# The small operations of five layer norms on GpSimd in place of VectorE, with other places for the side work

**Profile.** The page is one execution under the profiler, slowest core; times in us unless marked ns, Lnnn a source line. Parts: engine busy times, 40 slices in busy tenths (PEclk is TensorE's granted clock), DMA queues, the critical chain, the costliest instruction groups (busy, mean ns, idle before and its releaser), DMA issues. The chain is left out here.

```text
span 6265.4 us, 79937 instructions
## 1 busy us (share of the span) xinstructions
PE 4489.1 (72%) x21853; PEld 2872.4 (46%) x21900; DVE 4807.9 (77%) x6052; ACT 4183.9 (67%) x7079; POOL 4688.4 (75%) x2442
## 2 busy tenths in 40 slices
PE   7576677776777777677777777777677777777566
PEld 4244354444444444354444445444454444445444
DVE  5477787877878778787877878788787877878784
ACT  4566676677776767677666766767766666766562
POOL 0477778778877878777787877877777787877893
PEclk8787898988989889898988889889898988889787
DMA  3111111111111111111111111111111111111110
GB/s 121 36 46 44 46 53 46 53 42 43 62 47 44 46 64 42 45 52 47 55 42 51 55 47 42 57 55 42 43 54 44 55 42 58 50 45 45 39 45 28
DMA packets 152786, 308.71 MB, mean 49 GB/s; under 512 B 20870, under 2 KB 58310, under 8 KB 149926
## 3 DMA queue, kind: packets, MB, share of 16 engines
q1 hardware_dynamic: 152278, 302.80, 15.0%
HBM read 285.90 MB, written 16.84 MB: 48 GB/s over the span
## 5 line engine op out<-in xcount | busy, mean ns | idle before, releaser
L786 POOL TENSOR_TENSOR arena_m<-bS,arena_m 128x1024 f32<-128x1024 f32 x1024 | 2429.0, 2383 | 400.6 <-PE psum L1598 349.2
L1296 DVE TENSOR_TENSOR_SCAN arena_m<-psum,arena_m 128x512 f32<-128x512 f32 x2048 | 2441.3, 1208 | 85.2 <-POOL arena_m L786 33.6
L1598 PE MATMUL psum<-ident,arena_m 128*128 128x128 f32 x8192 | 1426.2, 309 | 1020.4 <-ACT hc L1025 762.6
L1598 PEld LDWEIGHTS psum<-ident,arena_m 128*128 128x128 f32 x8192 | 1066.9, 158 | 1662.2 <-issue 889.8
L1017 ACT ACTIVATE psum<-arena_m,Aneg 128x512 f32<-128x512 f32 x2048 | 1400.2, 693 | 520.9 <-DVE arena_m L1296 508.2
L797 POOL TENSOR_TENSOR arena_m<-arena_m,hc 128x1024 f32<-128x1024 f32 x512 | 1213.6, 2370 | 307.3 <-ACT hc L1025 306.5
L1307 DVE SCALAR_TENSOR_TENSOR arena_m<-psum,Ct,arena_m 128x512 f32<-128x512 f32 x1024 | 751.8, 734 | 395.8 <-PE psum L1598 392.2
L1025 ACT ACTIVATE hc<-psum,Ct 128x512 f32<-128x512 f32 x1024 | 697.0, 681 | 62.3 <-PE psum L1598 61.5
L886 ACT ACTIVATE arena_a<-psum 128x512 f32<-128x512 f32 (+3 forms) x1024 | 386.4, 441 | 412.5 <-PE psum L1411 368.7
L1411 PE MATMUL psum<-arena_a 64*128 64x512 f32 (+3 forms) x2048 | 464.4, 559 | 190.9 <-ACT arena_a L886 78.2
L1487 PE MATMUL psum<-wB,arena_a 128*128 128x352 f32 x1024 | 396.4, 519 | 26.4 <-ACT arena_m L992 24.4
(11 more groups left out here) (150 smaller groups left out, 7096.5 us busy)
## 6 DMA issues: line engine op xcount, KB each, us to landing
bS<-brow SPq DMA_DIRECT2D x512, 256.0 KB, 3.3
wB<-kept_B SPq DMA_DIRECT2D x16, 1408.0 KB, 6.2
wU<-kept_U SPq DMA_DIRECT2D x32, 512.0 KB, 5.8
wO<-kept_O SPq DMA_DIRECT2D x32, 512.0 KB, 5.4
wU<-kept_Z SPq DMA_DIRECT2D x32, 512.0 KB, 5.7
wA<-kept_A SPq DMA_DIRECT2D x16, 768.0 KB, 6.0
wB<-kept_B SPq DMA_DIRECT2D x16, 768.0 KB, 4.2
wA<-kept_A SPq DMA_DIRECT2D x16, 640.0 KB, 4.0
```

The costliest lines, as they stand in the source:

```text
L786: pool.tensor_tensor(hb[s % HBS][:, two, :], bS[:, s % 2, :].unsqueeze(1).to_broadcast([P, 2, T]), du[r][:, two, :], ALU.mult).then_inc(m_ ...
L1296: dve.tensor_tensor_scan(v, EB[j % EBS], v, 0.0, ALU.mult, ALU.add).then_inc(m_scan.sem, 1)
L1598: ins = pe.transpose(HT[i % 2][:, m * P:(m + 1) * P], hb[s % HBS][:, m, i * P:(i + 1) * P], ident[:, :])
```

**Starting point.**

| What | Value |
|---|---|
| median time of three runs | 6269.05 us |
| time of the profiled execution | 6267.12 us |
| span of the profiled execution | 6265.4 us |
| mean granted TensorE clock | 0.864 of full speed |
| VectorE busy | 4807.9 us (77%), 6052 instructions |
| GpSimd busy | 4688.4 us (75%), 2442 instructions |
| TensorE matmul busy | 4489.1 us (72%), 21853 instructions |
| ScalarE busy | 4183.9 us (67%), 7079 instructions |

**Task.**

```python
def _layernorm(x, axis=-1, eps=1e-05):
    m = jnp.mean(x, axis=axis, keepdims=True)
    v = jnp.var(x, axis=axis, keepdims=True)
    return (x - m) / jnp.sqrt(v + eps)
...
    x = x + _L0_attn_ref(_layernorm(x, axis=-1), ...)
    x = x + _L0_ffn_ref(_layernorm(x, axis=-1), ...)
    x = x + _L1_attn_ref(_layernorm(x, axis=-1), ...)
    x = x + _L1_ffn_ref(_layernorm(x, axis=-1), ...)
```

**Modification.** The four operations of `norm` and the addition of epsilon leave VectorE. GpSimd gets seven operations in their place, each after the one before it. ScalarE's logarithm takes epsilon as its bias, from a small tile that GpSimd fills at the start. TensorE and ScalarE get one wait each in the projection of the step sizes. The table of places is another one for nearly all side work; the rows of the norms and of GpSimd's masks and stream are shown.

```diff
...
-        r0 = mv[:, :, :, 1]
-        nq, rstd = lnv, ve
+        r0, nq, rstd = lnv, mv[:, :, :, 1], ve
...
-        ln_stat = [signal(f"ln_stat{n}", 2 * NT + 1) for n in range(5)]
+        ln_stat = [signal(f"ln_stat{n}", 2 * NT) for n in range(5)]
         ln_root = [signal(f"ln_root{n}", 2) for n in range(5)]
-        ln_scale = [signal(f"ln_scale{n}", 4) for n in range(5)]
+        ln_scale = [signal(f"ln_scale{n}", 7) for n in range(5)]
...
-        row("a_mask", None, 1, POOL=[10, 17, 17, 19, 19, 26, 28, 29, 39, 39, 40, 40, 44, 48, 48, 48])
+        row("a_mask", None, 1, POOL=[14, 16, 18, 19, 19, 26, 28, 28, 33, 34, 38, 38, 43, 47, 48, 48])
-        row("q_norm", None, -1, ACT=[67], DVE=[29])
-        row("f_norm", None, 1, ACT=[59], DVE=[58])
+        row("q_norm", None, -1, ACT=[64], POOL=[47])
+        row("f_norm", None, 1, ACT=[59], POOL=[57])
-        row("m_norm2", None, 1, ACT=[88], DVE=[87])
-        row("m_x", None, 1, POOL=[89])
-        row("m_norm3", None, 1, ACT=[91.4], DVE=[91])
+        row("m_norm2", None, 1, ACT=[88.2], POOL=[86])
+        row("m_norm3", None, 1, ACT=[91], POOL=[91])
-        row("a_norm", None, 2, ACT=[118], DVE=[117])
+        row("m_x", None, 1, POOL=[95])
+        row("a_norm", None, 2, ACT=[119], POOL=[118])
...
+            pool.memset(epscol[:, :], EPS).then_inc(eps_set.sem, 1)
...
+            def norm(n, b):
+
+                rt, o = ln_root[n], ln_scale[n]
+                pool.wait_ge(*ln_stat[n].by(b, 2 * NT))
+                apart(pool)
+                pool.tensor_scalar(ve[:, n, :], mv[:, n, :, 1], EPS, None, ALU.add).then_inc(o.sem, 1)
+                pool.wait_ge(*rt.by(b, 2))
+                pool.wait_ge(*o.by(b, 1))
+                pool.tensor_tensor(nq[:, n], r0[:, n, :], r0[:, n, :], ALU.mult).then_inc(o.sem, 1)
+                pool.wait_ge(*o.by(b, 2))
+                pool.tensor_tensor(nq[:, n], nq[:, n], ve[:, n, :], ALU.mult).then_inc(o.sem, 1)
+                pool.wait_ge(*o.by(b, 3))
+                apart(pool)
+                pool.tensor_scalar(nq[:, n], nq[:, n], -0.5, 1.5, ALU.mult, ALU.add).then_inc(o.sem, 1)
+                pool.wait_ge(*o.by(b, 4))
+                pool.tensor_tensor(rstd[:, n, :], nq[:, n], r0[:, n, :], ALU.mult).then_inc(o.sem, 1)
+                pool.wait_ge(*o.by(b, 5))
+                pool.tensor_tensor(shift[:, n, :], mv[:, n, :, 0], rstd[:, n, :], ALU.mult).then_inc(o.sem, 1)
+                pool.wait_ge(*o.by(b, 6))
+                apart(pool)
+                pool.tensor_scalar(shift[:, n, :], shift[:, n, :], -1.0, None, ALU.mult).then_inc(o.sem, 1)
+
+            work = {"a_norm": lambda b, _, k: norm(0, b), "f_norm": lambda b, _, k: norm(1, b), "m_norm2": lambda b, _, k: norm(2, b),
+                    "m_norm3": lambda b, _, k: norm(3, b), "q_norm": lambda b, _, k: norm(4, b), "a_mask": causal_mask, "q_quant": fp4_input, "q_htail": fp4_hidden, "m_x": stream, "p_dt": softplus_sum}
...
-                act.wait_ge(*ln_stat[n].by(b, 2 * NT + 1))
-                act.activation(lnv[:, n, :], ve[:, n, :], ACT.Ln).then_inc(ln_root[n].sem, 1)
+                act.wait_ge(*ln_stat[n].by(b, 2 * NT))
+                act.activation(lnv[:, n, :], mv[:, n, :, 1], ACT.Ln, bias=epscol[:, 0:1]).then_inc(ln_root[n].sem, 1)
...
-                act.wait_ge(*ln_scale[n].by(b, 4))
+                act.wait_ge(*ln_scale[n].by(b, 7))
...
+                act.wait_ge(*m_ct_ps.by(moved(b, r - 1), 2 - r))
...
-                dve.wait_ge(*st.by(b, 2 * NT))
-                dve.tensor_scalar(ve[:, n, :], mv[:, n, :, 1], EPS, None, ALU.add).then_inc(st.sem, 1)
-
-            def norm(n, b):
-
-                rt, o = ln_root[n], ln_scale[n]
-                dve.wait_ge(*rt.by(b, 2))
-                dve.scalar_tensor_tensor(nq[:, n, :], r0[:, n], -0.5, r0[:, n], ALU.mult, ALU.mult).then_inc(o.sem, 1)
-                dve.wait_ge(*o.by(b, 1))
-                dve.tensor_tensor(nq[:, n, :], nq[:, n, :], ve[:, n, :], ALU.mult).then_inc(o.sem, 1)
-                dve.wait_ge(*o.by(b, 2))
-                dve.scalar_tensor_tensor(rstd[:, n, :], nq[:, n, :], 1.5, r0[:, n], ALU.add, ALU.mult).then_inc(o.sem, 1)
-                dve.wait_ge(*o.by(b, 3))
-                dve.scalar_tensor_tensor(shift[:, n, :], mv[:, n, :, 0], -1.0, rstd[:, n, :], ALU.mult, ALU.mult).then_inc(o.sem, 1)
...
+                pe.wait_ge(*m_xd.by(b, r + 1))
...
```

More of the change, by code:

```diff
@@ L97, in block_kernel @@
         epsrow = sb("epsrow", [P, 1])
+        epscol = sb("epscol", [P, 1])
         qmask = sb("qmask", [P, G])
@@ L210, in block_kernel @@
         const_set = signal("const_set")
+        eps_set = signal("eps_set")
         zero_set = signal("zero_set")
@@ L281, in row @@
                     PLAN[eng][int(j)].append((j, piece, r, ahead, k))
-        row("d_turn", 1, -1, PE=[3.1, 3.2, 9.1, 9.2])
-        row("i_turn", 0, 0, PE=[3, 4, 9, 10], ACT=[3, 6, 10, 10])
-        row("d_gate", 1, -1, DVE=[6, 7, 9, 9])
+        row("d_turn", 1, -1, PE=[3, 5, 9, 9])
+        row("i_turn", 0, 0, PE=[3, 6, 8.1, 9], ACT=[4, 8, 9, 10])
+        row("d_gate", 1, -1, DVE=[5, 7, 9, 9])
         row("a_score", None, 1,
-            PE=[8, 8, 10, 10, 11.1, 11.2, 12.1, 13, 14, 14, 15, 15, 17.1, 19, 20, 20, 21.1, 21.2, 24, 24, 25, 25, 26, 26, 27, 28, 30.2, 31, 31, 31, 33, 33, 33, 34, 35.1, 36, 38.1, 38.2, 39.1, 40, 41, 41, 43, 43, 44, 44, 46, 46],
-            ACT=[8, 8, 11, 11, 12, 12, 14, 14.2, 15, 16, 16, 17, 20, 20, 21, 21, 22.1, 22.2, 24, 24, 25, 25, 27.1, 27.2, 30, 30, 31.1, 31.2, 32, 33, 34, 34, 35, 36, 37.1, 37.2, 40.1, 40.2, 41, 41, 42, 42, 44, 44, 45, 45, 48, 48])
@@ L289, in block_kernel @@
-        row("d_out", 1, -1, PE=[10, 11, 11.3, 12], DVE=[12, 14])
-        row("a_mask", None, 1, POOL=[10, 17, 17, 19, 19, 26, 28, 29, 39, 39, 40, 40, 44, 48, 48, 48])
[L291 to L296, removed]
@@ L297, in block_kernel @@
-        row("p_silu", 1, 0, ACT=[23])
-        row("q_norm", None, -1, ACT=[67], DVE=[29])
[L299 to L305, removed]
@@ L306, in block_kernel @@
-        row("a_wo", None, 1, PE=[53, 56], DVE=[55, 57])
-        row("z_silu", 0, 0, ACT=[55])
-        row("f_stat", None, 1, ACT=[58], DVE=[56, 57, 57])
-        row("f_norm", None, 1, ACT=[59], DVE=[58])
[L310 to L314, removed]
@@ L315, in block_kernel @@
-        row("i_turn", 1, 0, PE=[70, 70.1, 73, 74], ACT=[71, 72, 74, 74])
-        row("d_gate", 0, 0, DVE=[70, 70, 74, 74])
-        row("f_up", None, 1, PE=[71, 72, 74, 74, 75, 76.1], DVE=[73, 73, 75, 75, 78, 79])
-        row("f_silu", None, 1, ACT=[72.1, 74])
[L319 to L322, removed]
@@ L323, in block_kernel @@
-        row("z_in", 1, 0, PE=[84, 84, 85, 86], ACT=[87, 87, 88.2, 91.2])
-        row("m_norm2", None, 1, ACT=[88], DVE=[87])
-        row("q_gate", None, -1, PE=[89, 89, 94, 96, 101.1, 102, 106, 107.1], ACT=[88.1, 91.1, 95, 97, 102, 103, 108, 110])
-        row("m_stat3", None, 1, ACT=[91], DVE=[88, 88, 90])
-        row("m_x", None, 1, POOL=[89])
-        row("q_up", None, -1, PE=[91, 93, 97, 98.1, 103, 104.1, 107, 110.1], DVE=[92, 93, 98, 100, 104, 105, 109, 111])
-        row("q_silu", None, -1, ACT=[91.3, 97, 103, 110])
@@ L330, in block_kernel @@
-        row("m_norm3", None, 1, ACT=[91.4], DVE=[91])
-        row("m_turn", None, 1, PE=[93, 93], ACT=[93, 94])
-        row("q_hquant", None, -1,
[L333 to L344, removed]
@@ L345, in block_kernel @@
-        row("a_norm", None, 2, ACT=[118], DVE=[117])
[L346 to L366, removed]
+            PE=[8, 8.2, 10, 10.2, 11.1, 11.2, 12, 13, 14, 14, 15, 16, 17.1, 19.1, 20, 20, 22, 22, 22, 24, 25, 25, 26, 26, 29.1, 29.2, 30, 30, 30, 31, 32.1, 32.2, 34, 34, 37, 37, 38.1, 38.2, 39.1, 40, 41, 41, 43.1, 43.2, 44, 44, 46, 46],
@@ new lines, in block_kernel @@
+            ACT=[8, 8, 11, 11, 12, 12, 13, 14.1, 15, 16, 17, 17, 20.1, 20.2, 21, 21, 22.1, 22.2, 24, 24, 25, 26, 28, 28, 30, 30, 31, 32, 33, 33, 34, 34, 35.1, 37, 37.2, 37.3, 40.1, 40.2, 41, 41, 42, 42, 44, 44, 45, 45, 48, 49])
+        row("d_out", 1, -1, PE=[9, 10.1, 10.3, 11], DVE=[11, 12])
+        row("p_in", 1, 0, PE=[13, 16, 17, 21], ACT=[14, 18, 18, 22])
+        row("a_mask", None, 1, POOL=[14, 16, 18, 19, 19, 26, 28, 28, 33, 34, 38, 38, 43, 47, 48, 48])
+        row("p_conv", 1, 0, DVE=[15, 15, 15, 18, 18, 18, 19, 19, 19, 22, 22, 22])
@@ new lines, in block_kernel @@
+        row("a_weigh", None, 1, PE=[19, 29, 39, 49])
+        row("a_qmask", None, 1, ACT=[19, 19, 27, 35])
+        row("a_sums", None, 1, PE=[27, 32, 43, 51], ACT=[20, 30, 43, 51], DVE=[28, 33, 42, 51])
+        row("p_silu", 1, 0, ACT=[23])
+        row("q_stat", None, -1, ACT=[42], DVE=[25, 28, 38])
+        row("p_x", 1, 0, PE=[28, 28], ACT=[29])
+        row("p_rows", 1, 0, SP=[31])
+        row("p_c", 1, 0, PE=[32.3], DVE=[35])
+        row("p_dt", 1, 0, PE=[36, 38, 41, 45], ACT=[37.1, 40, 43, 45], DVE=[37, 40, 43, 45], POOL=[39, 42, 44, 51])
@@ new lines, in block_kernel @@
```

(79 more changed lines are left out.)

**Effect.** The kernel now needs 1.5% less time.

The change took 6167.15 us, the median of four runs (6164.77 to 6183.23 us), against 6264.05 us for the kernel before (four runs; the 6269.05 us of the forecast are the median of the first three). The ratio is 0.9851 with a 95% interval of 0.9829 to 0.9873, so the kernel became 97 us, or 1.5%, faster.

The account below looks back on a forecast made before the run. The prediction took the loop alternating VectorE scans with GpSimd products as the bound, side work filling its gaps. Its terms, 6269 - 150 + 55, gave about 6174 us; it forecast 6175 us, range 6070 to 6285 us.

Parts of the forecast that it names:

- The held operations: Norms' five small VectorE operations: 354 us together, about 64 needed, other 290 waiting for GpSimd; 150 us on the path.
- the share of 150 us: Somewhat under half of VectorE's 354 us lay on the path; the rest fell into idle time or was not urgent.
- What GpSimd pays: GpSimd's seven dependent operations per norm, 0.25 us each with handover: 1.7 us per norm, 140 us in all, 55 felt.
- The moved places: New places of side work, and two added waits, counted as nothing, uncertain by 50 us.
- The other side: GpSimd stands in norms for ScalarE's roots, delaying products: 240 us lost against 150, 6330 us; slower by over 0.2%: 0.20.

**Why the prediction was right.**

**The main cause.** The norms' small operations on VectorE, with ScalarE's wait for their result, cost the kernel before 144 us: with the small operations left out on all engines and the places kept, it took 6119.7 us in place of 6263.7. GpSimd's seven operations per norm, with the waits for them, cost 56 us in the places of the change: with them left out there, the time is 6111.2 us, and the change took 6167.15. Old and new places are 8 us apart when nobody does these operations. The gain of 97 us is 144 less 56 plus 8.

**The held operations: right.** The forecast read 290 of VectorE's 354 us as waiting for GpSimd, and 150 us of the 354 as lying on the path. The whole trace before bears out the first: 201 of the 400 small operations on VectorE took over 0.3 us, up to 2.30 us, and every one ended within 0.03 us after a GpSimd operation's end, which none of the other 199 did. Their time above 0.16 us each adds up to 290 us. Scans, which have an operand in PSUM, took 1.15 to 1.23 us throughout, beside GpSimd's products too. The Trainium skill, SBUF — State Buffer, section "Who interferes with whom", says that a VectorE operation with two inputs in SBUF contends with a GpSimd operation that reads SBUF, that a `tensor_scalar` can contend through its two-port modes, and that the one issued second blocks fully. The trace agrees for both kinds: of the four operations with two inputs 143 of 320 were held, of the addition of epsilon, a `tensor_scalar`, 58 of 80. That the ends coincide is shown; that a port is the reason rests on that page.

The 144 us measured, with an interval of 135 to 155 us, bear out the second; the share of 150 us was an estimate with no row of its own, so that it came this close is partly luck. Where the time went shows in the norm ahead of the first feed-forward block, the one that the forecast looked at. In the timelines of VectorE, GpSimd and ScalarE of the kernel before, three held operations in a row keep both the next scan (L1296) and ScalarE's application (L851, idle 6.68 us before it) waiting:

```profile
2998.79 2.27 DVE L1139 TENSOR_TENSOR lnv<-lnv,ve 128x4 f32<-128x4 f32 x1
3001.09 2.26 DVE L1141 SCALAR_TENSOR_TENSOR ve<-lnv,mv 128x4 f32<-128x4 f32 x1
3003.39 2.26 DVE L1143 SCALAR_TENSOR_TENSOR shift<-mv,ve 128x4 f32<-128x4 f32 x1
3005.57 1.21 DVE L1296 TENSOR_TENSOR_SCAN arena_m<-psum,arena_m 128x512 f32<-128x512 f32 x1
...
3003.30 2.33 POOL L786 TENSOR_TENSOR arena_m<-bS,arena_m 128x1024 f32<-128x1024 f32 x1
...
3005.68 2.07 ACT L851 ACTIVATE arena_a<-xA,shift,ve 128x256 f32<-128x256 f32 x4 [6.68 <-DVE shift L1143]
```

By the starts of the scans, the stretch from the 57th to the 65th scan of a period, where this norm lies, took 23.2 to 23.3 us before and 16.0 to 16.5 us with the small operations left out: 7 of the 9 us that a sequence lost. The norm of the last block, between the 25th and the 41st scan, has two operations held for 4.2 us in the sequence looked at, but ScalarE hardly waits for it, and there the two kernels took 48.9 and 48.5 us (medians). So a hold was paid where ScalarE stood for its result as well. Whether the held scans or ScalarE's standing cost the time, no run separates. The runs point to ScalarE: with the operations moved to GpSimd in VectorE's old slots, VectorE has none of them left, but ScalarE's waits for its norms stayed at 175.1 us against 174.7, and the kernel was not faster, at 6301.4 us. In the change these waits are 41.4 us.

**What GpSimd pays: right in sum, by other terms.** The forecast gave 1.7 us per norm, 140 us in all, of which 55 us would be felt. One norm takes 2.2 us from its first operation to the end of its last, where neither statistics nor root were waited for: the operations are 0.19 to 0.23 us, as estimated near 0.2, but each starts 0.1 to 0.2 us after the end of the one before it, and the forecast had 0.25 us for both. In the change, the busy time of the seven and the idle time ahead of the five later ones add up to 167 us, and GpSimd also stands 200 us for statistics and roots. The time felt was 56 us, ScalarE's wait for the result included, so most of this was not paid; that it fell into time in which GpSimd would have stood idle in any case is likely, but not shown.

**The moved places: wrong.** The forecast counted them as nothing, uncertain by 50 us. That is so only without the small operations (8 us). With them the places decide whether the change wins: the same GpSimd operations in VectorE's slots, with all else where it was before, took 6301.4 us, slower than before, and VectorE's operations in the new places took 6398.5 us. New places were worth 134 us to GpSimd's norms. The sum came out because the places of the change keep GpSimd's part at 56 us; in those of before it was 182 us. The forecast gave no reason for the smaller price, so that the sum came out is luck in this term.

**Which place.** The norm of the attention. In the slot that VectorE had for it, it stands on GpSimd behind six operations of 1.27 us, and ScalarE, in order, waits 8.75 us for it in the sequence looked at; in 16 sequences that would be 140 us, most of the 175 us that it waits for norms there. Put one slot earlier, ahead of them, with nothing else changed, the time fell from 6301.4 to 6204.5 us. Conversely, with those operations put ahead of the norm in the places of the change, it rose from 6167.2 to 6275.9 us, and all of the gain was gone. The places of the change have them behind it: there ScalarE waits 0.63 us for this norm. TensorE's mean granted clock went with the time, 0.846 and 0.859 in the first pair and 0.871 and 0.862 in the second, and its share was not taken apart. A rest of 37 us, between 6204.5 and 6167.2 us, belongs to other places and stays open.

**The other side.** The strongest way to a slower kernel was put at 6330 us, by GpSimd standing still for ScalarE's two root operations, 3 us a norm; its own terms, 240 us lost against 150 gained, add up to 6359 us. A slower kernel near that time exists, at 6301 us with the operations moved and the old places kept, but by another way: in it GpSimd's idle time for the root was 42 us in all, and ScalarE's for GpSimd was 175 us. The wait ran the other way, and a place in the table decides it.

**What to carry to other kernels.**

An operation of 4 elements that takes over 2 us is waiting, not working: look at whose operation ends where it ends, and price the move by leaving the operation out. On an in-order engine the length of a moved operation says little; what stands ahead of it in its queue, and who waits for its result, was worth 97 to 109 us here for one norm, as much as the whole gain. When a change moves work and re-places everything else, run each part alone, since each alone lost here.

**What the runs showed of the hardware that was not expected.**

The same small product was held on VectorE and never on GpSimd. On VectorE the same 4-element product took from 0.16 to 2.30 us. On GpSimd it took 0.20 us in all 80 cases (shortest 0.199, longest 0.203 us) beside a VectorE that was busy 73% of the span, as the line view of after shows:

```profile
L784 POOL TENSOR_TENSOR mv<-lnv x80: 199/202/203, 8.2 to 6077.3; 128x4 f32<-128x4 f32 x80
```

The columns behind the count are the shortest, median and longest duration in ns. In the trace after, all that ran on VectorE beside these 80 had an operand in PSUM, scans and weighings above all; what a VectorE operation with both inputs in SBUF would do to them is not shown. VectorE's own busy time is made of holds in part, and some come back elsewhere when places change, as the 51.5 us at the quantiser's scale did.
